# A two-layer relational graph network: edges ordered by type within each tile by the product that turns them, type weights held for a whole group of tiles, products turned back, ScalarE copying all of it out of PSUM

## The diff under test

The edges of a tile get a place: 32 columns for each type, 256 for the tile, an edge standing at 32 times its type plus its rank among the tile's edges of that type. The ranks are worked out once in the setup, on TensorE and VectorE; if a type had more than 32 edges in a tile, the kernel would take its slow branch. `turn` becomes a product with a placing matrix (`columns`, 128x256 a tile, made by VectorE, with the inverse count as its value) instead of a transpose, so its output is 256 columns wide a tile. `products` then runs one weight at a time as the stationary operand, over the 32 columns of that type of all four tiles; its output is turned (features on partitions), so it is copied out, transposed back (`turned_back`), and copied out again. `node_sums` has two matmuls a tile instead of one. In layer 0 each group's place-to-row map is computed by 8 narrow matmuls (`place_column`) and two small VectorE instructions (`places_in`). `by_type`, the weight differences and the per-group loads of the edge types are gone. The lead of the loops is one group longer.

```diff
-    HB, XB, SM, OB = 20, 4, 3, 4
-    LEAD, LAST_LEAD = (20, 9), 7
+    HB, XB, SM, OB = 20, 4, 2, 4
+    LEAD, LAST_LEAD = (20, 9), 8
+    CAP = 32
+    RC = R * CAP
+    NH = RC // P
# VectorE
-                def by_type(g, l):
-                    ...
-                    dve.wait_ge(type_in, types_count(gg))
-                    dve.wait_ge(m_ready, gg + 1)
-                    wait(dve, y_ps, gg - MKS[l] + 1)
-                    for r in range(R - 1):
-                        ins = v.scalar_tensor_tensor(mk[:, m, r, 0:n], types, float(r), mt[:, gg % MT, 0:n],
-                                                     ALU.is_equal, ALU.mult)
-                    ins.then_inc(mk_ready, 1)
+                def columns(g, l):
+                    ...
+                    for j, t in enumerate(tiles(g)):
+                        ins = v.tensor_scalar(pm[:, gg % 2, j, :], iota_f[:, :], slot_t[:, t:t + 1], inv_t[:, t:t + 1],
+                                              ALU.is_equal, ALU.mult)
+                    ins.then_inc(set_ready, 1)
+                def places_in(g):
+                    w = len(tiles(g))
+                    dve.wait_ge(place_ps, g + 1)
+                    at = ps_t[1][:, 0:NH * H].rearrange("p (b j) -> p b j", b=NH)
+                    own.link(v.tensor_scalar(place_i[:, :, 0:w], at[:, :, 0:w], 0.25, None, ALU.add))
+                    dve.sem_inc(rounded, 1)
+                    own.link(v.tensor_copy(place_at[:, g, :, 0:w], place_i[:, :, 0:w]))
                 def same_node(g, l):
                     ...
-                    for t in tiles(g):
-                        c = slice(t // NG * D, (t // NG + 1) * D)
-                        ins = v.tensor_scalar(sm[:, gg % SM, c], iota_f[:, :], ikey_t[:, t:t + 1], inv_t[:, t:t + 1],
-                                              ALU.is_equal, ALU.mult)
+                    for b in range(NH):
+                        ins = v.tensor_tensor(sm[:, gg % SM, b, 0:w, :], iota_f[:, 0:P].unsqueeze(1).to_broadcast([P, w, P]),
+                                              place_at[:, g, b, 0:w].unsqueeze(2).to_broadcast([P, w, P]), ALU.is_equal)
# ScalarE, order of one step
-                    message(i + 1)  root_of(i + 3)  products_out(i - 1)  sums_out(i - 2)  carry(i - 1)  normalised(i + 3)
+                    carry(i - 2)  sums_out(i - 3)  root_of(i + 4)  products_out(i, 0)  first_half(i - 1)  message(i + 2, 0)
+                    normalised(i + 4)  products_out(i, 1)  second_half(i - 1)  message(i + 2, 1)  half_normalised(i + 4)
# TensorE
-                for j in range(len(tiles(g))):
-                    last = te.transpose(ps_turn[:, j * D:(j + 1) * D], hb[:, hb_slot(gg), j, :], ident[:, :])
+                    for j in range(a, b):        # two tiles for each half h
+                        last = te.matmul(ps_turn[:, (j - a) * RC:(j - a + 1) * RC], hb[:, hb_slot(gg), j, :], pm[:, gg % 2, j, :],
+                                         start=True, stop=True)
-                for r in range(R - 1):
-                    te.matmul(ps_y[gg % 2][:, c], mk[:, gg % MKS[l], r, c], w_sb[l][:, r * D:(r + 1) * D], start=r == 0, stop=False)
-                last = te.matmul(ps_y[gg % 2][:, c], mt[:, gg % MT, c], w_sb[l][:, (R - 1) * D:R * D], start=False, stop=True)
+                    for q in range(n):           # n = 4 types for each half b
+                        r = b * n + q
+                        last = te.matmul(to[:, 0:w, q, :], w_sb[l][:, r * D:(r + 1) * D], mt_at(gg)[:, 0:w, r * CAP:(r + 1) * CAP],
+                                         start=True, stop=True)
+                def turned_back(g, b, l):
+                    ...
+                    for j in range(len(tiles(g))):
+                        last = te.transpose(ps_s[b][:, c], yts[:, gg % 2, b, j, :], ident[:, :])
                 def node_sums(g, l):
                     ...
-                    last = te.matmul(ps_o[gg % 2][:, c], sm[:, gg % SM, c], yb[:, gg % 2, j, :], start=True, stop=True)
+                    for b in range(NH):
+                        last = te.matmul(ps_o[gg % 2][:, c], sm[:, gg % SM, b, j, :], yb[:, gg % 2, b, j, :],
+                                         start=b == 0, stop=b == NH - 1)
```

More of the change, by code:

```diff
@@ L458, in gnn_kernel @@
         type_in = sem("type_in")
+        of_type_ready = sem("of_type_ready")
+        earlier_ps = sem("earlier_ps")
+        rank_ready = of_type_ready
+        ranks_ps = earlier_ps
+        half_ps = sem("half_ps")
+        yh_ps = sem("yh_ps")
+        yt_ready = sem("yt_ready")
+        back_ps = sem("back_ps")
+        yb1_ready = sem("yb1_ready")
         tails_ready = sem("tails_ready")
@@ L584, in slot_uses, with copies @@
             return gg // ring + 1
+        def copies(j):
+            return pm[:, j % 2, :, :].rearrange("p j (h e) -> p (j h) e", h=NH)
         def hb_slot(gg):
@@ L624, in xb_parts @@
             return [(0, P, 0, w, T * g - 1)]
[L626 to L637, removed]
         def xb_count(gg):
@@ L716, in _ @@
                         edge_rows(n, l)
[L717 to L726, removed]
+                    if n >= LAG:
+                        window_rows(n - LAG, l)
+                    k = early_half(n)
                     if l == 0 and k is not None:
@@ L749, in _ @@
                         table_dma(sp, own_at(i).rearrange("p (c d) -> p c d", d=D), h1_tab, OWN_FIRST[i], own_in[i % 2], True)
-                for g in range(NG - 8, NG):
-                    if g + 4 < NG:
-                        types_near(g + 4, l)
+                for g in range(NG - LAG, NG):
                     window_rows(g, l)
@@ L765, in _ @@
                 if l == 0:
-                    for g in range(NG - 4, NG):
+                    for g in range(NG - 5, NG):
                         if early_half(g) is not None:
@@ L836, in scatter @@
                     pool.wait_ge(ob_ready, gg + 1)
-                if t // NG == 2 and g + 4 < NG:
-                    pool.wait_ge(tr_ps, gg + 5)
+                if t // NG == 2 and g + 5 < NG:
+                    pool.wait_ge(tr_ps, gg + 6)
                 if not add and t in WIDE:
@@ L972, in _ @@
             own.link(v.tensor_scalar(behind[:, :], behind[:, :], -1.0, 1.0, ALU.mult, ALU.add))
-            own.link(v.tensor_tensor(keep[:, :, :], dstf[:, :, 0:P], dstf[:, :, 1:P + 1], ALU.not_equal))
+            own.mark(v.tensor_tensor(keep[:, :, :], dstf[:, :, 0:P], dstf[:, :, 1:P + 1], ALU.not_equal))
+            dve.wait_ge(cols_ps, 3)
+            own.link(v.tensor_copy(type_t[:, :], ps_s[1][:, :]))
+            for r in range(R):
+                v.tensor_scalar(of_type[:, r, :], type_t[:, :], float(r), None, ALU.is_equal).then_inc(of_type_ready, 1)
             own.mark(v.tensor_scalar(agree[:, :, :], keep[:, :, :], -1.0, 1.0, ALU.mult, ALU.add))
@@ L1005, in _ @@
             dve.sem_inc(cols_ready, 1)
-            dve.wait_ge(cols_ps, 2)
             own.link(v.tensor_copy(dst_t[:, :], ps_t[1][:, :]))
+            for r in range(R):
+                dve.wait_ge(earlier_ps, r + 1)
+                v.scalar_tensor_tensor(of_type[:, r, :], type_t[:, :], float(r), ps_s[r % 2][:, :],
+                                       ALU.is_equal, ALU.mult).then_inc(rank_ready, 1)
+            own.link(v.tensor_scalar(falls[:, :], falls[:, :], 0.0, None, ALU.is_gt))
+            dve.wait_ge(ranks_ps, R + 1)
+            own.link(v.tensor_copy(ranks[:, :], ps_t[0][:, :]))
+            own.link(v.tensor_tensor_reduce(out=srcf[:, :, :].rearrange("p b e -> p (b e)"), in0=ranks[:, :], in1=zeros[:, 0:NTP], scale=1.0,
+                                            scalar=0.0, op0=ALU.subtract, op1=ALU.max, accum_out=most[:, 0:1]))
+            own.link(v.tensor_scalar(most[:, :], most[:, :], CAP - 0.5, None, ALU.is_gt))
+            own.link(v.tensor_tensor(falls[:, :], falls[:, :], most[:, :], ALU.max))
+            dve.sem_inc(falls_ready, 1)
             dve.wait_ge(flag_ps, 1)
@@ L1095, in counts_in @@
                 def counts_in():
-                    dve.wait_ge(inv_ps, 1)
+                    dve.wait_ge(inv_ps, 5)
                     own.link(v.tensor_copy(inv_t[:, :], ps_t[1][:, :]))
                     own.link(v.memset(inv_t[0:1, :], 1.0))
[L1101 to L1105, removed]
+                if sorted_:
+                    own.link(v.scalar_tensor_tensor(slot_t[:, 0:NT], type_t[:, 0:NT], float(CAP), ranks[:, 0:NT], ALU.mult, ALU.add))
+                else:
+                    own.link(v.tensor_copy(slot_t[:, 0:NT], type_t[:, 0:NT]))
                 def flat(ap):
@@ L1130, in group_scales @@
                     wait(dve, h_ready, g - 1)
+                    if g >= 2 and early_half(g - 2) is not None:
+                        dve.wait_ge(eh_ready, early_half(g - 2) + 1)
                     dve.wait_ge(sd_ready, g + 1)
@@ new lines, in masked_by_type @@
+                def masked_by_type(g, l):
+                    gg = l * NG + g
```

(108 more changed lines are left out.)

533 lines of the change are left out of this document (331 added, 202 removed).

## The program it belongs to

```python
# x: (50000, 128) f32; src, dst, edge_type: (50000,) int32; edge_attr: (50000, 128) f32
# L = 2 layers, R = 8 types, weight (L, R, 128, 128), root (L, 128, 128)
def _rgcn_edge_conv(h, xe, src, dst, etype, w, rt, b):
    m = jax.nn.relu(h[src] + xe)
    n = h.shape[0]
    seg = etype * n + dst
    sums = jax.ops.segment_sum(m, seg, num_segments=R * n)
    cnt = jax.ops.segment_sum(jnp.ones((m.shape[0],), m.dtype), seg, num_segments=R * n)
    mean = sums / jnp.maximum(cnt, 1.0)[:, None]
    out = jnp.einsum('rnd,rdo->no', mean.reshape(R, n, -1), w)
    return out + h @ rt + b

h = jnp.maximum(_layernorm(x), 0.0)
for l in range(L):
    h = _rgcn_edge_conv(h, edge_attr, src, dst, edge_type, weight[l], root[l], bias[l])
    h = _batch_norm(h, gamma[l], beta[l])
    if l != L - 1:
        h = jax.nn.relu(h)
return x + h
```

## The kernel as it stood

| | |
|---|---|
| median of 3 timed runs | 2602.09 us (2561.02 to 2603.41) |
| the profiled execution, its own time | 2574.1 us |
| its span in the profile | 2572.2 us |
| granted TensorE clock, mean | 0.935 |
| TensorE matmuls busy | 2232.7 us, 87% |
| VectorE busy | 1922.7 us, 75% |
| ScalarE busy | 976.3 us, 38% |
| GpSimd busy | 1683.1 us, 65% |

### One profiled run, no edit

The page is one execution under the profiler, slowest core; times in us unless marked ns, Lnnn a source line. Parts: engine busy times, 40 slices in busy tenths (PEclk is TensorE's granted clock), DMA queues, the critical chain, the costliest instruction groups (busy, mean ns, idle before and its releaser), DMA issues. The chain is left out here.

```text
span 2572.2 us, 50771 instructions
## 1 busy us (share of the span) xinstructions
PE 2232.7 (87%) x18308; PEld 2150.5 (84%) x18308; DVE 1922.7 (75%) x5090; ACT 976.3 (38%) x2076; POOL 1683.1 (65%) x1375
## 2 busy tenths in 40 slices
PE   2599999999998888996999999888787878869966
PEld 1499999999998888996999999778777777769855
DVE  9699999999988884887887886566555555547654
ACT  0245666566555443442232222222222122214465
POOL 7777677777777773003778878888888888871000
PEclk9799999999999998997999999998999898889966
DMA  9866777776665544996444443333333333328799
GB/s 339 315 184 188 217 209 216 209 211 208 215 196 168 170 132 177 418 418 229 131 131 131 128 117 113 91 100 97 90 93 94 88 91 92 85 87 329 278 375 403
DMA packets 368343, 486.16 MB, mean 189 GB/s; under 512 B 42760, under 2 KB 274426, under 8 KB 368088
## 3 DMA queue, kind: packets, MB, share of 16 engines
q1 hardware_dynamic: 300242, 303.02, 36.7%
q0 software_dynamic: 46192, 99.84, 13.4%
q10 hardware_dynamic: 21654, 79.99, 7.7%
HBM read 306.81 MB, written 175.88 MB: 188 GB/s over the span
## 5 line engine op out<-in xcount | busy, mean ns | idle before, releaser
L1592 PE MATMUL ps_y<-arena 128*128 128x128 f32 x11032 | 1390.8, 279 | 35.4 <-DVE arena L1162 35.3
L1592 PEld LDWEIGHTS ps_y<-arena 128*128 128x128 f32 x11032 | 1325.1, 195 | 70.5 <-DVE arena L1162 39.1
L1162 DVE SCALAR_TENSOR_TENSOR arena<-arena 128x512 f32<-128x512 int32 (+1 forms) x1386 | 849.6, 682 | 68.8 <-PE ps_y L1593 64.5
L845 POOL DMA_INDIRECT acc<-arena x550 | 664.2, 1208 | 197.9 <-issue 158.8
L830 POOL DMA_INDIRECT arena<-h_rows,arena x394 | 558.1, 1416 | 305.3 <-DMA h_rows<-chunk_mem 185.6
L830 POOL DMA_INDIRECT arena<-in_x_dram,arena x394 | 443.7, 1126 | 132.7 <-issue 115.5
L1396 ACT ACTIVATE arena<-ps_y 128x512 f32<-128x512 f32 (+1 forms) x198 | 117.8, 595 | 793.6 <-PE ps_y L1593 793.6
L1593 PE MATMUL ps_y<-arena 128*128 128x128 f32 x1576 | 306.7, 276 | 0.0
L1147 DVE TENSOR_TENSOR arena<-arena,bn_b 128x512 f32<-128x512 f32 (+1 forms) x99 | 68.8, 695 | 300.3 <-DMA arena<-h_rows,arena 300.3
L1580 PE MATMUL ps_t<-ident,arena 128*128 128x128 f32 x788 | 132.8, 295 | 155.8 <-DVE arena L1150 134.0
L1388 ACT ACTIVATE arena<-ps_t 128x512 f32<-128x512 f32 (+1 forms) x198 | 115.9, 585 | 384.3 <-PE ps_t L1580 384.0
(11 more groups left out here) (249 smaller groups left out, 2071.3 us busy)
## 6 DMA issues: line engine op xcount, KB each, us to landing
arena<-in_edge_attr_dram SPq DMA_DIRECT2D x190, 256.0 KB
arena<-in_edge_type_dram SPq DMA_DIRECT2D x190, 256.0 KB
chunk_mem<-acc SPq DMA_DIRECT2D x55, 512.0 KB, 10.9
acc<-arena ACTq DMA_DIRECT2D x28, 896.0 KB, 22.4
acc<-arena SPq DMA_DIRECT2D x28, 896.0 KB
arena<-in_x_dram SPq DMA_DIRECT2D x45, 512.0 KB, 9.7
arena<-acc SPq DMA_DIRECT2D x43, 512.0 KB, 10.6
chunk_mem<-hn_rows SPq DMA_DIRECT2D x41, 512.0 KB, 11.8
```

Source lines behind the costliest of these rows:

```text
L845: pool.indirect_dma_start(out=acc[l], out_offset=at(idx_t[:, t:t + 1]), in_=ob[:, gg % OB, t // NG, :], in_offset=None, **how).then_inc(co ...
L1162: ins = v.scalar_tensor_tensor(mk[:, m, r, 0:n], types, float(r), mt[:, gg % MT, 0:n], ALU.is_equal, ALU.mult)
L1592: te.matmul(ps_y[gg % 2][:, c], mk[:, gg % MKS[l], r, c], w_sb[l][:, r * D:(r + 1) * D], start=r == 0, stop=False)
```

## Measured

Faster: a run takes 8.7% less time than it did.

The kernel after takes 2345.86 us (median of 10 runs, 2340.82 to 2353.96) against 2583.68 us (median of 10 runs, 2561.02 to 2610.11) for the kernel before. The ratio is 0.9129, 95% interval 0.9093 to 0.9164. The ratio leaves out the runs that are over 1.5% above the fastest of their kernel, four of the ten of before and none of after, so it is nearer to 1 than that of the two medians. The profiled execution after took 2354.5 us with a span of 2352.4 us, 219.8 us less than the span of before.

What follows compares the result with a forecast made beforehand. It took GpSimd to bound layer 1, and ScalarE's copies with a nearly full GpSimd to hold layer 0. Terms -190 - 20 + 15, near -190 us, gave 2415 us, range 2330 to 2540 us.

Steps and rivals of the forecast that it cites:

- Layer 1 was forecast at 190 us less: Layer 1, paced by GpSimd: about 75 groups fall from 12.4 to 9.9 us, saving 190 us.
- The reading of the 4.4 us transfer: Layer 1: the seventh indirect transfer of a group can't be written while VectorE's run of seven type copies lasts.
- the warning that VectorE's new work would hold some up: Layer 1: VectorE's new work runs some 3 us in one piece, so a group takes 9.9 us, not 9.0 us.
- Layer 0 was forecast at 20 us less: Layer 0: a group stays near 8.4 us, from 8.63 us, saving 20 us.
- ScalarE's chain of copies: Layer 0: four more copies of 0.6 us a group bring ScalarE from 4.9 to 7.3 us busy or more, with waits.
- a nearly full GpSimd: Layer 0: GpSimd's instructions and the 0.3 us between them already make 782 of 800 us.
- its own sum for TensorE: Layer 0: TensorE's remaining records take about 6.2 us a group, plus up to 1.5 us for the narrow matmuls.
- The setup was forecast at 15 us more: Setup before the layers: the added work costs 15 us.
- The strongest way to the other side: Layer 0 groups take 9.8 us (+115 us), layer 1's long transfer stays: 2730 us; slower by over 2% had chance 0.08.

## Afterwards

### Why the prediction was right

The main cause of the shorter time is that in layer 1 GpSimd's indirect transfers are no longer held up while VectorE makes its seven copies by type. It gave 182 of the 220 us by which the span became shorter, and GpSimd is full there, so what its transfers take is what the layer takes. GpSimd's own account in us (670 transfers a layer; behind most is a gap of 0.3 us, and where GpSimd waited longer, the whole wait is counted as longer wait in place of the gap):

| | sum of transfers | longer waits | first to last |
|---|---|---|---|
| layer 0 before | 754.4 | 48.7 | 997.3 |
| layer 0 after | 685.9 | 82.2 | 960.7 |
| layer 1 before | 914.3 | 2.2 | 1120.0 |
| layer 1 after | 734.3 | 2.2 | 940.1 |

In layer 1 the 180 us are the transfers' and nothing else's. The cause is shown from both sides. With VectorE's copies kept and a gap behind all but the last of them in layer 1, the kernel before took 2402.22 us, against 2572.06 us for the unchanged kernel beside it (ratio 0.9346), and no transfer of layer 1 was over 1.5 us. With one gap alone in each run of seven it took 2376.39 us (one run; 2564 to 2611 us unchanged), and its layer 1 was as short as that of the kernel after (880 against 895 us between the first and last edge sum; 1077 us before). With seven such instructions put back to back into layer 1 of the kernel after, it took 2716 us in place of 2346 us; with the same seven set apart by waits, 2457 us.

- Layer 1 was forecast at 190 us less, 75 groups falling from 12.4 to 9.9 us; it lost 182 us. That these are so near is in part luck. Only the last 57 groups had been in the slow rhythm, and they lost more each, from 12.6 to 9.8 us on average: 159 us. The first 41, which TensorE paced, lost 23 us. The reading of the 4.4 us transfer was right, and so was the warning that VectorE's new work would hold some up: ten transfers of 2.2 us. The Trainium skill, "SBUF — State Buffer", section "Who interferes with whom", says that VectorE and GpSimd share one pair of ports as an exclusive lock, and that a VectorE instruction with two inputs in SBUF contends with what GpSimd reads. The trace agrees in kind: the 4.4 us transfers ended 0.85 us behind VectorE's run. It differs in two points. The page has the lock held for one instruction, and here a transfer was held over up to seven; and the page says that two-input instructions like `tensor_tensor` were not seen to stall such transfers, while the run of before had two inputs in SBUF and transfers waited for its end. That ports are the reason is not shown by any run here; what is shown is the wait for a gap in VectorE's stretch.
- Layer 0 was forecast at 20 us less, and lost 54 us. This is the term that was mis-sized. The forecast kept a group at 8.4 us, held by ScalarE's chain of copies and a nearly full GpSimd, though its own sum for TensorE came to 7.7 us. Measured, a group took 7.91 us, back to back on TensorE, up to about the 70th, and ScalarE's four added copies fitted in beside it (439 of 500 us busy); 47 of the 54 us lie in these first 70 groups. GpSimd's transfers were kept at their old length in the forecast; they went from 1.13 to 1.02 us on average (754.4 and 685.9 us over 670), 68 us in sum, of which 34 us came back as longer waits at GpSimd. A single one of these waits, for the first sums of the layer to be copied out, is of 28.1 us, where before the first was of 3.8 us; the forecast had nothing for it. With TensorE relieved further, by leaving out seven of the eight narrow matmuls, layer 0 gained 20 us only.
- The setup was forecast at 15 us more and took 12 us.
- The strongest way to the other side had ScalarE at 9.8 us a group in layer 0 and the long transfers staying. Neither came. The second half would have come with another unbroken stretch of VectorE of the old length, as the run with the seven instructions put back (2716 us) shows.
- The measured time, 2345.86 us, is 69 us below the likeliest, 2415 us, and near the lower end of the range, 2330 to 2540 us. Some 25 us of that are the changes (220 us of span measured, 195 us forecast). The larger part is the point from which the forecast counted: it took 195 us off 2602 us, the median of three runs, while the profiled execution of before took 2574.1 us.

Open: why transfers are held up when the run of copies stands straight behind the building of the node matrices (57 of 60 in layer 1), and not when it stands straight behind a small instruction, as in layer 0 (0 of 283). The trace shows both, and no run isolates the kind or the length of what stands ahead. The gain of layer 0 was not tested by keeping its copies and parting them either, as that of layer 1 was; how its 54 us divide between shorter transfers and TensorE's shorter group stays open, for the run that was to tell, with three narrow matmuls of each group done twice, was spoilt by TensorE's clock.

### What to carry to other kernels

When GpSimd issues indirect transfers, add up its transfers and the gaps behind them before looking at the busiest engine: a full GpSimd at 80% "busy" sets the time while TensorE looks like the limit. Then look at the length of single transfers against VectorE's unbroken stretches; where many are long, try a short wait inside VectorE's stretch first. Here one wait in each run of layer 1 took 198 us off the span (one run, 2572.2 to 2374.5 us in the traces), and the rewrite took off 220 us. Beware of rhythms: once the waiting engine's start hangs on the delayed transfer, a collision that is rare by chance can come back in every group, as it did in 56 of the last 57 here.

### What the runs showed of the hardware that was not expected

- GpSimd's indirect transfers waited for the end of a whole run of VectorE instructions, and not for the end of one. Of 60 that began while seven 128x512 two-input copies ran straight behind the node matrices, 57 took 4.0 to 5.5 us in place of 1 us, and 56 of these ended 0.82 to 0.87 us behind the run. With a gap of 0.12 us behind each copy, transfers that began at the same places took 0.97 to 1.49 us. In runs that began after a wait the median was 1.5 us and none was over 1.8 us.
- A float32 matmul record with one column took as long as one with 128 columns, some 0.11 us from start to start, so the 16 records of eight narrow matmuls cost a group about 1.8 us of TensorE, an estimate from that pace.
- TensorE's granted clock fell although the engine was never idle. With 22 one-column records among 30 in a row (608.1 to 611.4 us) it went from 1.00, the 2.4 GHz level, to 0.55, near the 1.2 GHz level, for the next 3.8 us, and so in nearly every group; in the same place of the kernel after, where three narrow matmuls fewer run, it stayed at 1.00 (605.4 to 613.3 us). The Trainium skill, "TensorE: Matmul & The Clock Gate", section "The HAM clock gate", says that activity releases the throttle; here the clock fell on an engine that the profile shows busy without a break. It cost about 1.7 us a group (10.24 - 7.91 - 0.67), an estimate, and the kernel 176 us together with the added matmuls.
